# A four-layer graph network on one core: ScalarE's root moved behind two units, weights one pair up in GpSimd's order, loads freed of stores

## The diff under test

Five edits. In a pair, ScalarE issues two hidden units instead of one ahead of the root, and takes its squares in another order (the wait for VectorE's statistics comes after 4 squares instead of 8). GpSimd's weights of pair m+2 stand where those of pair m+1 stood, and at the start of the middle stage they come after 5 and 7 groups of hidden units instead of all after 8; groups 0 and 1 are formed before the last chunk's second and third part, and only groups 6 and 7 wait for the last parts. SP issues the load of chunk n ahead of the store of chunk n-6 instead of chunk n-4. VectorE takes the row sums of a chunk right after its first statistics, two steps sooner. VectorE starts the middle stage after one slot's last store instead of all four.

```diff
--- before.py
+++ after.py
@@ -232,6 +232,7 @@
         l3_relu = sem("l3_relu"); l3_out = sem("l3_out"); third_bias_ready = sem("third_bias_ready")
         adjt_plus = sem("adjt_plus"); adj_diag = sem("adj_diag"); x4_ready = sem("x4_ready")
 
+        LATER = SLOTS + 2
         FIRST_LOADS, SECOND_LOADS, WEIGHT_LOADS = 2, 6, 9
 
         block = ctx.enter_context(nc.Block())
@@ -284,9 +285,13 @@
 
                     sp.wait_ge(adj_turned, r * SLOTS + (c + 1 - SLOTS))
                     sp.wait_ge(rowsum, r * SLOTS + (c + 1 - SLOTS))
-                    load(r * SLOTS + c, c)
-                    store_a((r - 1) * SLOTS + c, c)
-
+                    n = r * SLOTS + c
+                    load(n, c)
+                    if n >= LATER:
+                        store_a(n - LATER, (n - LATER) % SLOTS)
+
+            for n in range(CHUNKS - LATER, (ROUNDS - 1) * SLOTS):
+                store_a(n, n % SLOTS)
             sp.wait_ge(a_stored[0], 16 * ROUNDS)
             for b in range(GRING):
                 load_rows(b, b)
@@ -375,8 +380,9 @@
 
             def step1(r, q):
                 on(add_identity, r, q, 2)
-                on(second_part, r, q, 4)
-                on(third_part, r, q, 4)
+                if (r, q) != (ROUNDS, SLOTS - 1):
+                    on(second_part, r, q, 4)
+                    on(third_part, r, q, 4)
                 on(beta_term, r, q, 3)
                 on(beta_add, r, q, 3)
 
@@ -410,16 +416,25 @@
                 g = group_at(it, k)
                 pool.wait_ge(z_ready, 2 * g + 2)
                 pool_hidden(g + RING, k + RING)
-                weights(g // 2 + 1)
+                weights(g // 2 + 2)
                 pool.wait_ge(z_ready, 2 * g + 4)
                 pool_hidden(g + RING + 1, k + RING + 1)
 
-            for g in range(SLOTS):
+            for g in range(2):
+                pool_hidden(g, g - HEAD)
+            second_part(CHUNKS - 1, SLOTS - 1, ROUNDS - 1)
+            third_part(CHUNKS - 1, SLOTS - 1, ROUNDS - 1)
+            for g in range(2, SLOTS):
+                pool_hidden(g, g - HEAD)
+            pool.wait_ge(beta_added, CHUNKS + SLOTS)
+            for g in range(SLOTS, SLOTS + 2):
+                if g == SLOTS + 1:
+                    weights(0)
                 pool_hidden(g, g - HEAD)
             pool.wait_ge(a_part2, CHUNKS)
-            for g in range(SLOTS, RING):
-                pool_hidden(g, g - HEAD)
-            weights(0)
+            pool_hidden(RING - 2, RING - 2 - HEAD)
+            weights(1)
+            pool_hidden(RING - 1, RING - 1 - HEAD)
             for k in range(-HEAD, 0, 2):
                 pool_pair(0, k)
             for it in range(0, ITERS - 1):
@@ -445,13 +460,12 @@
                 nc.gpsimd.tensor_tensor(chunk(X, n), chunk(X, n), H[c][:], ALU.add).then_inc(x2_ready, 1)
 
             pool.wait_ge(beta_added, CHUNKS + SLOTS)
-            weights(PAIRS - 3)
+            weights(PAIRS - 2)
             scale_u(0, 0, 0)
             residual2(0, 0, 0)
-            weights(PAIRS - 2)
+            weights(PAIRS - 1)
             scale_u(1, 1, 0)
             residual2(1, 1, 0)
-            weights(PAIRS - 1)
 
             def add_bias2(n, c, k):
                 pool.wait_ge(ln[2].h, n + 1)
@@ -557,21 +571,22 @@
             def act_pair(it, k):
                 more = k + RING < BODY or not isinstance(it, int) or it < ITERS - 1
                 squares(group_at(it, k), k, 1, range(QUAD))
-                squares(group_at(it, k + 1), k + 1, 0, range(QUAD))
                 act.wait_ge(pair_stats, group_at(it, k) // 2 + 1)
                 squares(group_at(it, k), k, 0, range(2, QUAD))
+                squares(group_at(it, k + 1), k + 1, 0, range(QUAD))
                 squares(group_at(it, k + 1), k + 1, 1, range(QUAD))
                 if more:
-                    act_hidden(group_at(it, k + RING), k + RING, on_act(k + RING)[:1])
+                    act_hidden(group_at(it, k + RING), k + RING, on_act(k + RING))
+                    act_hidden(group_at(it, k + RING + 1), k + RING + 1, on_act(k + RING + 1)[:1])
                 deviation(it * (BODY // 2) + (HEAD + k) // 2, k)
                 if more:
-                    act_hidden(group_at(it, k + RING), k + RING, on_act(k + RING)[1:])
-                    act_hidden(group_at(it, k + RING + 1), k + RING + 1, on_act(k + RING + 1))
+                    act_hidden(group_at(it, k + RING + 1), k + RING + 1, on_act(k + RING + 1)[1:])
 
             for g in range(SLOTS):
                 act_hidden(g, g - HEAD, on_act(g - HEAD))
-            act.wait_ge(a_part2, CHUNKS)
             for g in range(SLOTS, RING):
+                if g == RING - 2:
+                    act.wait_ge(a_part2, CHUNKS)
                 act_hidden(g, g - HEAD, on_act(g - HEAD))
             act.wait_ge(deg_ready, 1)
             nc.scalar.activation(DSQ[:], DINV[:], ACT.Sqrt).then_inc(deg_root, 1)
@@ -732,10 +747,10 @@
                     second_bias()
                     late_constants()
                 on(stats1, r, q, 2)
-                on(row_sums, r, q, 2)
                 on(scale_shift(ln[1]), r, q, 2)
                 on(keep_b, r, q, 4)
                 on(stats0, r, q, 0)
+                on(row_sums, r, q, 0)
                 on(full_a, r, q, 3)
                 on(scale_shift(ln[0]), r, q, 0)
                 on(residual1, r, q, 1)
@@ -817,9 +832,7 @@
             nc.vector.tensor_copy(MASK[:], PS[:, 7, 0:GRAPHS]).then_inc(setup_step, 1)
             dve.wait_ge(a_prod, CHUNKS)
             dve.wait_ge(ab_ready, CHUNKS)
-            dve.wait_ge(a_part2, CHUNKS)
-            for c in range(SLOTS):
-                dve.wait_ge(a_stored[c], 16 * (ROUNDS + 1))
+            dve.wait_ge(a_stored[0], 16 * (ROUNDS + 1))
             unit_pair_stats(0, -HEAD)
             dve.wait_ge(deg_root, 1)
             nc.vector.reciprocal(DINV[:], DSQ[:]).then_inc(dinv_ready, 1)
```

## The computation

```python
h = relu(layernorm(x)); x = x + relu(einsum('bnm,bmh->bnh', adj, h @ W) + b)      # layer 0
h = relu(layernorm(x))                                                          # layer 1
hi, hj = h @ W1[:H], h @ W1[H:]
hid = relu(hi[:, :, None, :] + hj[:, None, :, :] + b1)       # 64 x 128 x 128 x 128
y = layernorm(hid @ W2 + b2) * gamma + beta
x = x + einsum('bij,bijh->bih', adj, y)
# layers 2 and 3: a graph convolution with degree scaling, an aggregation with a two-layer MLP
```

## The kernel as it stood

| | before |
|---|---|
| time, median of 3 runs (lowest to highest) | 2695.25 us (2693.03 to 2698.61) |
| the profiled execution, its own time | 2694.54 us |
| its span in the profile | 2692.5 us |
| busy: PE, DVE, ACT, POOL | 2563.7, 2595.9, 2592.2, 2564.1 us |
| chain that ended last, by engine | ACT 87%, DVE 5%, issue 3%, PE 3% |
| window 1000 to 1500 us, busy: PE, DVE, ACT, POOL | 490.70, 495.74, 500.00, 499.16 us |
| window 160 to 170 us, busy: PE, DVE, ACT, POOL | 7.83, 0.54, 8.81, 10.00 us |
| window 170 to 180 us, busy: PE, DVE, ACT, POOL | 6.83, 8.01, 2.56, 8.42 us |

### Its profile

One profiled execution on the slowest core, in us unless ns is written; L12 is line 12 of the kernel. 1 busy time (PEld: TensorE's weight loads), 2 busy tenths in 40 slices (PEclk: granted clock), 3 DMA queues, 4 the chain that ended last, 5 costly groups with the idle time before them and its releaser, 6 DMA issues.

```text
span 2692.5 us, 76447 instructions
## 1 busy us (share of the span) xinstructions
PE 2563.7 (95%) x19585; PEld 2351.7 (87%) x19585; DVE 2595.9 (96%) x10403; ACT 2592.2 (96%) x16835; POOL 2564.1 (95%) x7329
## 2 busy tenths in 40 slices
PE   6879999999999999999999999999999999999977
PEld 4569999999999999999999999999999999999965
DVE  7859999999999999999999999999999999999998
ACT  5879999999999999999999999999999999999966
POOL 4689999999999999999999999999999999999965
PEclk9989999999999999999999999999999999999989
DMA  4410000000000000000000000000000000000012
GB/s 99 118 25 7 7 7 4 7 7 7 7 4 7 7 7 7 4 7 7 7 6 6 7 7 7 4 7 7 7 7 4 7 7 7 7 4 22 2 36 75
DMA packets 77831, 39.31 MB, mean 15 GB/s; under 512 B 28624, under 2 KB 77392, under 8 KB 77392
## 3 DMA queue, kind: packets, MB, share of 16 engines
q1 hardware_dynamic: 77392, 34.43, 4.9%
HBM read 23.93 MB, written 10.49 MB: 13 GB/s over the span
## 4 chain that ended last, share of the span: by engine, by line
ACT 87%; DVE 5%; issue 3%; PE 3%; POOL 1%; DMA 1%; SPq 0%; DVEq 0%; POOLq 0%; ACTq 0%
ACT JUNK L553 66%; ACT ARENA L539 16%; ACT STD L545 3%; PE PS L887 1%; ACT ARENA L485 1%; DVE ST L617 1%; DVE ARENA L766 1%; DMA ARENA<-in_adj 1%; POOL ARENA L396 1%; DVE X L862 0%; DVE X L848 0%; DVE MV L623 0%; DVE NM L633 0%; PE PS L934 0%; PE PS L935 0%
## 5 line engine op out<-in xcount | busy, mean ns | idle before, releaser
L396 POOL TENSOR_SCALAR ARENA<-NA,PB 128x128 f32<-128x128 f32 x6656 | 2307.4, 369 | 0.0
L766 DVE SCALAR_TENSOR_TENSOR ARENA<-PS,W,ARENA 128x128 f32<-128x128 f32 x8064 | 2132.7, 335 | 0.0
L553 ACT ACTIVATE JUNK<-PS 128x128 bf16<-128x128 f32 x7168 | 1923.8, 451 | 13.6 <-PE PS L975 13.5
L553 ACT ACTIVATION_READ_ACCUMULATOR JUNK<-PS 128x1 f32 x7168 | 1887.5, 384 | 0.0
L975 PE MATMUL PS<-NW2C,ARENA 128*128 128x128 f32 x13312 | 1821.5, 275 | 0.0
L975 PEld LDWEIGHTS PS<-NW2C,ARENA 128*128 128x128 f32 x13312 | 1738.3, 192 | 32.6
L969 PE MATMUL PS<-AROWS,SEL 128*128 128x512 bf16 x2048 | 782.7, 382 | 49.5 <-DVE ARENA L766 5.5
L539 ACT ACTIVATE ARENA<-NA,PB 128x128 f32<-128x128 f32 x1536 | 723.0, 560 | 1.0 <-POOL ARENA L361 1.0
L975 PEld LDWEIGHTS PS<-W2C,ARENA 128*128 128x128 f32 x3072 | 499.8, 191 | 34.2 <-ACT ARENA L539 3.5
L975 PE MATMUL PS<-W2C,ARENA 128*128 128x128 f32 x3072 | 509.2, 275 | 3.2 <-POOL ARENA L396 3.2
L969 PEld LDWEIGHTS PS<-AROWS,SEL 128*128 128x128 bf16 x2048 | 200.4, 98 | 145.4 <-DVE ARENA L766 144.6
(11 more groups left out here) (100 smaller groups left out, 783.2 us busy)
## 6 DMA issues: line engine op xcount, KB each, us to landing
ARENA<-in_adj SPq DMA_DIRECT2D x32, 256.0 KB, 4.1
a_scratch<-ARENA SPq DMA_DIRECT2D x16, 384.0 KB, 3.5
AROWS<-a_scratch SPq DMA_DIRECT2D x64, 96.0 KB, 2.2
X<-in_x SPq DMA_DIRECT2D x16, 256.0 KB, 4.0
ADJS<-in_adj SPq DMA_DIRECT2D x64, 64.0 KB, 1.8
out_x<-X SPq DMA_DIRECT2D x16, 256.0 KB, 2.4
W<-in_L_gnn_W SPq DMA_DIRECT2D x4, 64.0 KB, 2.7
B0R<-in_L_gnn_b SPq DMA_DIRECT2D x1, 64.0 KB, 4.6
```

Of the source, the lines that this page charges most:

```text
L396: ins = nc.gpsimd.tensor_scalar(HID[:, slot(k), u, :], NA[:, g // GPG * P:g // GPG * P + P], PB[:, j:j + 1], -BIG, ALU.min, ALU.max)
L553: ins = nc.scalar.activation(JUNK[:, b % (BANKS // 2), u, :], PS[:, b, u * P:u * P + P], ACT.Square, accum_out=VAR[:, slot(k) * UG + i, 2:3])
L766: ins = nc.vector.scalar_tensor_tensor(out=part, in0=z, scalar=W[:, pslot(k), w:w + 1], in1=part, op0=ALU.mult, op1=ALU.add)
```

## Forecast, written ahead of the run

The prediction took ScalarE, at 4.69 us per pair, to bound the long middle stage. From 2695.25 us it took 9 us for that stage's start and 4 us for the first stage: 2682 us, 2664 to 2692 in 8 of 10 cases.

## Measured

The edit saved 0.51% of the run time.

| | before | after |
|---|---|---|
| time, median | 2694.14 us (4 runs, 2692.65 to 2698.61) | 2679.27 us (4 runs, 2679.11 to 2680.0) |
| ratio to before, 95% interval | | 0.9949 (0.9936 to 0.9961) |
| the profiled execution, its own time | 2694.54 us | 2679.11 us |
| its span | 2692.5 us | 2677.1 us |

What follows compares the result with a forecast made beforehand.

Steps and rivals of the forecast that it cites:

- the two terms of the start: Start of the middle stage: 19 units fewer ahead of the first weights, 6.5 us; GpSimd's idle time used, 2 to 3 us.
- The root's move: Middle stage, ScalarE's root behind a second unit: the wait only takes back the lead of starts over completions; 0 us.
- GpSimd as the cap: Middle stage: GpSimd's 13 units and weights take 4.67 us per pair, limiting any gain below ScalarE's 4.69 to some 10 us.
- The start of the middle stage: Before the first weights: 33 units instead of 52, 13 of them in GpSimd's former waiting time; 9 us gained.
- 19 units fewer: Start of the middle stage: GpSimd forms 19 units fewer before the first weights; 6.5 us gained.
- The groups formed in GpSimd's idle time: Start of the middle stage: 13 units run before the last chunk's parts, while GpSimd used to wait; 2 to 3 us.
- The first stage: Loads held by stores: weight loads waited 11.8 us for the adjacency, most hidden by the ScalarE and VectorE loop; 4 us gained.
- The row sums' move: First stage: the row sums move into time in which VectorE waits; 0 us.
- All of it is kept: After the start of the middle stage: its 9 us stay to the end, since ScalarE then runs without a gap.
- The slower side: Each of 512 pairs: 0.07 us returning as a wait adds 36 us, giving 2718 us; slower by over 0.2% had chance 0.08.

## Afterwards

### Why the prediction was right

The kernel took 2679.27 us where 2682 were forecast, and it was 14.9 us faster where 13 were. The main cause of the gain is the start of the middle stage: with that part alone the kernel took 2677.62 us against 2686.49 us on the same chip, and in the trace its third root came 20.3 us after the first stage's end instead of 30.9 us. The first stage gave 3.6 us more. That the sum came so near owes something to luck: the two terms of the start were booked 0.7 to 1.7 us too high together, and 2.5 us at the start and 1.4 us later stood in no term. Point by point:

- **The root's move is worth nothing: right.** The step was that ScalarE starts instructions faster than it ends them, and that the 0.10 us gap ahead of the root only takes back the lead. With the root's place changed alone the kernel took 2687.16 us against 2686.49 us. In that run roots started 4.59 us apart for two pairs, each 0.10 us longer than the last, and ended 4.70 us apart; then a root took 0.6 us and the starts fell to the pace of the ends, because the next square now started only when TensorE had filled its bank, 0.04 us after it. That pace is the work itself: in the kernel before, completions of a pair add up to 14 squares in 3.62 us, three units in 0.87 and a root in 0.20, together 4.69.
- **GpSimd as the cap, put at 4.67 us: right, though mid-run rows look otherwise.** In mid-run GpSimd is not seen waiting, and its pairs take 4.69 us on average like ScalarE's: six in eight take 4.65 to 4.68 us, two take some 4.75 and 4.80. In the kernel before:

```profile
1031.79 4.49 POOL L396 TENSOR_SCALAR ARENA<-NA,PB 128x128 f32<-128x128 f32 x13
...
1036.55 4.63 POOL L396 TENSOR_SCALAR ARENA<-NA,PB 128x128 f32<-128x128 f32 x13
```

So GpSimd could be what holds the period. The changed kernel speaks against it: right after the start its first 16 pairs of GpSimd take 4.66 us on average (weights at 160.27, 164.92, 169.58 and on), and the roots follow with starts 4.65 us apart (168.24, 172.89), while they grow from 0.41 us to 0.57 over five pairs and their ends stand 4.68 to 4.69 us apart. The other engines can do 4.66 then; ScalarE's ends can't, and in mid-run the period is 4.69 us. With the root put right behind the squares GpSimd too fell to 4.82 us per pair.

- **The start of the middle stage, 9 us booked, was 10.3 us: right in the mechanism, a term short.** 19 units fewer ahead of the first weights were booked at 6.5 us and gave 6.1: so much sooner the first weights came when, of the changed kernel, groups 0 and 1 alone were put back behind the last chunk's parts (2681.85 us, against 2679.51 us on the same chip). The groups formed in GpSimd's idle time were booked at 2 to 3 us and gave 1.7 at the first weights, as in that run GpSimd idled for no more than 1.36 + 0.30 us. What was not in the sum is TensorE: from the first weights to the third root it took 10.45 us before (171.72 to 182.17) and 7.97 us after (160.27 to 168.24), 2.5 us less. Its clock accounts for it: behind the long pause of the kernel before three banks took 2.11, 2.13 and 1.75 us instead of some 1.11 us each, 2.7 us more. No run changed the clock alone.
- **The first stage, 4 us booked of the 11.8 us for which TensorE's weight loads waited for the adjacency, was 3.6 us: right.** With the loads ahead of the stores and the row sums moved, and nothing else, the stage ended 3.5 us sooner and the kernel took 2683.78 us against 2686.49 us. Three of the loads stood on the chain; the others hid behind the loop through ScalarE and VectorE, 7.4 us per chunk.
- **The row sums' move at 0** was not tried alone and stays argued. VectorE waited for ScalarE at the last step of a chunk (L670 before, L685 after) for 23.7 us before and 13.4 us after, so there was waiting time to move them into.
- **All of it is kept: right, and a little more.** The 13.9 us gained by the third root were 14.4 at the last pairs and 15.4 at the end. The cause of the 0.4 us in between and of the 1.0 us in the last stage stays open.
- **The slower side**, a root 0.29 us later, or weights ahead of hidden units that TensorE needs sooner, coming back as a wait in each pair, did not happen: with the root moved alone the period stayed 4.69 us, and with the weights moved and the new start alone it was 4.68 us.

### What to carry to other kernels

A gap ahead of an instruction on an engine with overlapping instructions is lost time only if the ends show it too: compare the distance of ends and of starts over one period, above all in a stretch where the gap is absent. When all engines are at 98% in the steady part, look at the seams: what must be produced ahead of the first consumer, in which order, and what the consumer does in the meantime. Put into the prologue only what the first consumer needs, and put independent work ahead of an instruction that waits.

### What the runs showed of the hardware

**ScalarE's starts run ahead of its ends by up to about 0.3 us.** Within a pair a square (128x128) with its accumulator read starts 0.25 us after the one before and ends 0.259 us after it (3.62 / 14); its duration on the timeline grows from 0.28 us after an idle time to 0.40 to 0.60 us in the steady run. So durations there are the lead plus the work, not the work. The Trainium skill, in Perfetto Trace Analysis, section "DVE / Act Engine Instruction", says that the start shown is when an instruction begins in the engine and the end is when its writes are acknowledged; that agrees with a duration that grows while the work is the same. In the kernels with the root moved the lead stops at a root of 0.64 us because the next square has to wait for its bank; how far it could go without that no run here shows.

**A pause of TensorE cost more than the pause.** The timeline of PE in the kernel before, behind the wait for the first weights:

```profile
173.17 0.61 PE L969 MATMUL PS<-AROWS,SEL 128*128 128x512 bf16 x1 [5.34 <-DVE ARENA L766]
...
175.28 0.63 PE L969 MATMUL PS<-AROWS,SEL 128*128 128x512 bf16 x1
175.71 1.91 PE L975 MATMUL PS<-NW2C,ARENA 128*128 128x128 f32 x8
177.41 0.63 PE L969 MATMUL PS<-AROWS,SEL 128*128 128x512 bf16 x1
```

and of the kernel after at the same work:

```profile
161.71 0.39 PE L982 MATMUL PS<-AROWS,SEL 128*128 128x512 bf16 x1 [0.44 <-DVE ARENA L781]
...
162.83 0.38 PE L982 MATMUL PS<-AROWS,SEL 128*128 128x512 bf16 x1
163.04 1.05 PE L988 MATMUL PS<-NW2C,ARENA 128*128 128x128 f32 x8
163.93 0.38 PE L982 MATMUL PS<-AROWS,SEL 128*128 128x512 bf16 x1
```

The windows (busy time of PE, PEld, DVE, ACT and POOL with instructions, then the granted clock), before and then after:

```profile
170.00:175.00 5.00, 1.83 (x8) 1.79 (x9) 3.01 (x12) 0.79 (x4) 4.36 (x14) 0.69 0.00 0
175.00:180.00 5.00, 5.00 (x28) 4.66 (x27) 5.00 (x21) 1.78 (x13) 4.06 (x13) 0.63 0.02 5
```
```profile
160.00:165.00 5.00, 4.56 (x38) 4.28 (x35) 4.47 (x18) 4.83 (x34) 5.00 (x16) 1.00 0.01 2
```

The clock is given as a share of full speed; 0.69 and 0.63 are means over 5 us. Over 173.2 to 177.4 us it was 0.50 throughout, and over 168 to 171 us, in the pause, still 1.00. After 5.34 us of idling, a bank of four units took 2.11 to 2.13 us, at the lower of the two clock levels (1.2 GHz); after 0.44 us of idling it took 1.10 to 1.12 us at the full 2.4 GHz. So the 5.89 us for which VectorE waited before came with some 2.5 us of slow matrix work behind them. The Trainium skill, in TensorE: Matmul & The Clock Gate, section "What's actually happening", says that a TensorE left idle is clocked at 1.2 GHz and comes back to 2.4 GHz with work; the trace agrees, with 2.12 us against 1.11 us for the same bank.

**One trace ran its steady part 6 us faster.** With the new start of the middle stage alone the traced execution had roots 4.67 to 4.68 us apart, where the other traces with one unit or two ahead of the root had 4.69. Over 512 pairs 0.012 us are 6 us: from the third root to the end it took 2503.9 us, the kernel before 2510.3. Whether this belongs to that kernel or to that execution is not shown. The changed kernel, the only one traced twice, had 4.69 us both times; but the untraced times of one kernel differ by as much (with the first stage's edits alone 2682.34 to 2689.71 us, the traced one being the longest). As this is more than the first stage's part of the change, parts of that size are read here from the marks in the traces.
